# Two-layer attention and expert kernel: reordered attention border, statistics and gates moved between engines, filler products

### Which function is being tuned?

```python
x = x + tanh(g_xattn[0]) * retention(layernorm(x), ctx)          # layer 0
x = x + tanh(g_ffn[0])   * experts(layernorm(x), Wg, W_in, W_out)  # 8 experts, top 2, capacity 640
x = x + tanh(g_xattn[1]) * attention(layernorm(x), ctx, ctx, Wq.., padding)  # 16 blocks, causal
x = x + tanh(g_ffn[1])   * experts(layernorm(x), gate_w, w1, w2)   # 8 experts, top 2, silu
...
def _layernorm(x, axis=-1, eps=1e-05):
    m = jnp.mean(x, axis=axis, keepdims=True)
    v = jnp.var(x, axis=axis, keepdims=True)
    return (x - m) / jnp.sqrt(v + eps)
...
logits = jnp.einsum('td,ed->te', xt, gate_w)
w_topk, sel = jax.lax.top_k(logits, K)          # K = 2
w_topk = jax.nn.softmax(w_topk, axis=-1)
```

### What was edited?

The layer norm's statistics of quad 2 ahead of the second expert layer move from VectorE to ScalarE (`row_sums`: a sum by `Identity` and a squared sum by `Square`, four activations each). The gate values, a softmax of two, move from VectorE to GpSimd (difference, times the root) and ScalarE (Exp, Ln, Exp, two scalings). Their transfer is issued ahead of the last quad's rows. ScalarE copies the last two context quads out before its table load and its weight split; VectorE joins quad 0 before it takes the last value gates. In the border loop `row_terms` and `highest` stand ahead of `chosen`, and the last step is written out on its own. TensorE gets 16 products without a reader behind the values.

```diff
+        tg2 = sb("tg2", [P, 1])
+        sums = sb("sums", [P, QB])
...
-            sp.wait_ge(gate_rows_ready, 1)
-            sp.dma_start(tiles(xn_rows[1], 0, NB)[:, :, D:DG], gate_rows[:, :, :]).then_inc(gate_out, 16)
+                if q == NQ - 2:
+                    sp.wait_ge(gate_rows_ready, 1)
+                    sp.dma_start(tiles(xn_rows[1], 0, NB)[:, :, D:DG], gate_rows[:, :, :]).then_inc(gate_out, 16)
...
+            gate_step = (NQ - 1) * K + 1
+            pool.wait_ge(oh_ready, 2)
+            pool.tensor_tensor(rr[:, 0, :], top[:, :, 1], top[:, :, 0], ALU.subtract).then_inc(pool_chain, 1)
+            pool.wait_ge(pool_chain, gate_step)
+            pool.wait_ge(sd_ready, VAR[3, NQ - 1])
+            pool.tensor_tensor(rr[:, 0, :], rr[:, 0, :],
+                               rstd[:, place(3, 0):place(3, NQ), :].rearrange("p q b -> p (q b)"), ALU.mult)\
+                .then_inc(e_arg, 1)
...
+            context_out(2)
+            context_out(3)
             act.preload_act_table_set("natural_log_exp_and_others")
...
             split1(win_in[1], 16, win_hi[1], piece_in)
-            context_out(2)
-            context_out(3)
...
-            for t in range(NQ):
+            for t in range(NQ - 1):
                 rows_turned(t)
                 if t >= 1:
                     exponents(t - 1)
-                if t + 1 < NQ:
-                    root(2, t + 1)
-                else:
-                    root(3, 0)
+                root(2, t + 1)
                 queries_out(t)
-                if t + 1 < NQ:
-                    normalise(2, t + 1, xn[:, 0])
-                else:
-                    last_norm(0)
+                normalise(2, t + 1, xn[:, 0])
                 if t >= 1:
                     shares_turned(t - 1)
+            root(3, 0)
+            rows_turned(NQ - 1)
+            exponents(NQ - 2)
+            last_norm(0)
+            queries_out(NQ - 1)
+            shares_turned(NQ - 2)
             root(3, 1)
+            last_norm(1)
             exponents(NQ - 1)
             shares_turned(NQ - 1)
-            last_norm(1)
-            for q in (NQ - 2, NQ - 1):
-                root(3, q)
-                last_norm(q)
-
-            part_part(1)
+
+            def row_sums(q):
+
+                act.wait_ge(pv_used, q + 1)
+                m = place(3, q)
+                junk = flat(xT[:, :, :]).rearrange("p (b d) -> p b d", b=QB)
+                for b in range(QB):
+                    ins = act.activation(junk[:, b, :], xs[:, q * QB + b, :], ACT.Identity,
+                                         accum_out=sums[:, b:b + 1])
+                ins.then_inc(sum_ready, 1)
+                act.wait_ge(sum_ready, 1)
+                act.activation(mv[:, m, :, 0], sums[:, :], ACT.Copy, scale=1.0 / D).then_inc(mean_ready, 1)
+                act.wait_ge(mean_ready, 1)
+                for b in range(QB):
+                    ins = act.activation(junk[:, b, :], xs[:, q * QB + b, :], ACT.Square, scale=-1.0,
+                                         bias=mv[:, m, b, 0:1], accum_out=mv[:, m, b, 1:2])
+                ins.then_inc(square_ready, 1)
+                act.wait_ge(square_ready, 1)
+                root(3, q, scale=1.0 / D)
+
+            row_sums(NQ - 2)
+            root(3, NQ - 1)
+            last_norm(NQ - 2)
             act.wait_ge(e_arg, 2)
             act.activation(rr[:, 1, :], rr[:, 0, :], ACT.Exp).then_inc(e_ready, 1)
+            act.wait_ge(e_ready, 2)
+            act.activation(rr[:, 2, :], rr[:, 1, :], ACT.Ln, bias=c("ones")[:, 0:1]).then_inc(e_ready, 1)
+            act.wait_ge(e_ready, 3)
+            act.activation(rr[:, 3, :], rr[:, 2, :], ACT.Exp, scale=-1.0).then_inc(e_ready, 1)
+            act.wait_ge(e_ready, 4)
+            act.activation(gate_rows[:, :, 0], rr[:, 3, :], ACT.Copy, scale=tg[:, 3:4])
+            act.activation(gate_rows[:, :, 1], rr[:, 3, :], ACT.Identity, scale=tg2[:, :], bias=tg[:, 3:4])\
+                .then_inc(gate_rows_ready, 1)
+            last_norm(NQ - 1)
+            part_part(1)
...
-                    if layer == 1 and n == 2:
-                        gate_values()
...
             value_gates(2)
-            value_gates(3)
...
             joined(0)
+            value_gates(3)
             values_joined(2)
             coefs(2, 0)
-            for t in range(NQ):
-                if t + 1 < NQ:
-                    joined(t + 1)
+            for t in range(NQ - 1):
+                joined(t + 1)
                 if t >= 2:
                     attended(t - 2)
-                if t + 1 < NQ:
-                    coefs(2, t + 1)
-                else:
-                    coefs(3, 0)
+                coefs(2, t + 1)
                 if t == 0:
                     values_joined(3)
+                row_terms(t)
                 if t >= 2:
                     norm_stats(3, t - 2)
-                    chosen(t - 2)
-                row_terms(t)
                 highest(t)
                 if t >= 1:
                     shares(t - 1)
                     mixed_logits(t - 1)
-            coefs(3, 1)
+                if t >= 2:
+                    chosen(t - 2)
+            coefs(3, 0)
+            attended(NQ - 3)
+            norm_stats(3, NQ - 3)
+            chosen(NQ - 3)
+            row_terms(NQ - 1)
+            coefs(3, NQ - 3)
+            highest(NQ - 1)
+            shares(NQ - 2)
+            mixed_logits(NQ - 2)
             attended(NQ - 2)
             chosen(NQ - 2)
             shares(NQ - 1)
             mixed_logits(NQ - 1)
             chosen(NQ - 1)
             one_hots(1)
-            norm_stats(3, NQ - 2)
             attended(NQ - 1)
             norm_stats(3, NQ - 1)
             coefs(3, NQ - 2)
...
             coefs(3, NQ - 1)
-            gate_diff()
             maps(1, smi[:, 2, :])
...
             values(2)
             values(3)
+            for n in range(16):
+                pe.matmul(PA[:, 0, 0:P], ident, decay, start=True, stop=True)
```

More of the change, by code:

```diff
@@ L260, in build @@
         var_ready, sd_ready = sem("var_ready"), sem("sd_ready")
+        sum_ready, mean_ready, square_ready = sem("sum_ready"), sem("mean_ready"), sem("square_ready")
         ln_ready, root2_ready = sem("ln_ready"), sem("root2_ready")
@@ L547, in gate1 @@
                 pool.tensor_tensor(at, xg1[j % 2][:, D + 1:D + 2], second[:, j:j + 1], ALU.mult)                    .then_inc(pool_chain, 1)
-                pool.wait_ge(pool_chain, (NQ - 1) * K + j + 1)
+                pool.wait_ge(pool_chain, gate_step + j + 1)
                 pool.tensor_tensor(at, at, xg1[j % 2][:, D:D + 1], ALU.add).then_inc(slot_gate_ready, 1)
@@ L591, in _, with root @@
             act.wait_ge(cf_in, 16)
-            def root(n, q):
-                act.wait_ge(var_ready, VAR[n, q])
+            def root(n, q, scale=1.0):
+                if (n, q) != (3, NQ - 2):
+                    act.wait_ge(var_ready, VAR[n, q] - ((n, q) == (3, NQ - 1)))
                 m = place(n, q)
-                act.activation(lnv[:, m, :], mv[:, m, :, 1], ACT.Ln, bias=c("eps")).then_inc(ln_ready, 1)
+                act.activation(lnv[:, m, :], mv[:, m, :, 1], ACT.Ln, bias=c("eps"), scale=scale).then_inc(ln_ready, 1)
                 act.wait_ge(ln_ready, VAR[n, q])
@@ L974, in _ @@
                 choose(q)
[L976 to L988, removed]
             def one_hots(layer):
@@ L1094, in masks @@
                 dve.tensor_copy(ident16[:, :], ident).then_inc(pad_ready, 1)
+                link(dve.tensor_scalar(tg2[:, :], tg[:, 3:4], -2.0, None, ALU.mult))
                 dve.wait_ge(mask_in, 16)
```

### Where does the old version spend its time?

One profiled execution on the slowest core, in us unless ns is written; L12 is line 12 of the kernel. 1 busy time (PEld: TensorE's weight loads), 2 busy tenths in 40 slices (PEclk: granted clock), 3 DMA queues, 4 the chain that ended last, 5 costly groups with the idle time before them and its releaser, 6 DMA issues.

```text
span 607.4 us, 12186 instructions
## 1 busy us (share of the span) xinstructions
PE 536.6 (88%) x3567; PEld 484.5 (80%) x3572; DVE 332.7 (55%) x817; ACT 303.5 (50%) x645; POOL 227.1 (37%) x256
## 2 busy tenths in 40 slices
PE   2889899999999999778990399999999999999991
PEld 1677799999999999757770288989898989898981
DVE  2878735665566555374778744445534454444520
ACT  3655436664666554326554235445644554545530
POOL 2300664445444633230000133535443445343531
PEclk9786789999999999689996589999999999999997
DMA  8944343344434442440123144544443445342231
GB/s 260 368 165 139 79 152 127 107 164 147 147 99 176 143 151 91 162 138 2 36 93 131 37 157 99 123 108 104 106 111 107 109 104 111 104 114 35 36 44 18
DMA packets 51726, 71.43 MB, mean 118 GB/s; under 512 B 7056, under 2 KB 43408, under 8 KB 51696
## 3 DMA queue, kind: packets, MB, share of 16 engines
q1 hardware_dynamic: 40752, 50.31, 25.5%
q0 software_dynamic: 10944, 20.76, 15.6%
HBM read 50.72 MB, written 20.33 MB: 117 GB/s over the span
## 4 chain that ended last, share of the span: by engine, by line
PE 67%; DVE 17%; issue 6%; ACT 4%; DMA 2%; SPq 1%; DVEq 1%; POOL 0%; POOLq 0%; ACTq 0%
PE PA L1542 24%; PE PD L1542 21%; PE PC L1542 8%; PE PC L1743 3%; DVE stats L886 3%; PE PB L1399 2%; PE PD L1399 2%; PE PB L1554 2%; DVE ys L1038 2%; DVE xs L1173 1%; DVE wlo L1159 1%; PE PB L1725 1%; PE PA L1399 1%; DMA xs<-x 1%; DVE xs L1209 1%
## 5 line engine op out<-in xcount | busy, mean ns | idle before, releaser
L1542 PE MATMUL PD<-whi,hhi 128*128 128x256 f32 x420 | 122.8, 292 | 0.0
L1542 PE MATMUL PD<-wlo,hhi 128*128 128x256 f32 x420 | 118.6, 282 | 0.0
L1542 PE MATMUL PD<-whi,hlo 128*128 128x256 f32 x420 | 118.6, 282 | 0.0
L554 POOL DMA_INDIRECT out<-ys,row_o x35 | 55.8, 1595 | 107.3 <-DVE ys L1350 107.0
L1542 PEld LDWEIGHTS PD<-whi,hhi 128*128 128x128 f32 x420 | 79.9, 190 | 0.6
L1542 PEld LDWEIGHTS PD<-wlo,hhi 128*128 128x128 f32 x420 | 80.1, 191 | 0.0
L1542 PEld LDWEIGHTS PD<-whi,hlo 128*128 128x128 f32 x420 | 80.1, 191 | 0.0
L844 ACT ACTIVATE hhi<-PC 128x512 fp32r<-128x512 f32 x70 | 38.0, 595 | 67.8 <-PE PC L1743 67.8
L534 POOL DMA_INDIRECT xg<-xn_rows,row_x x38 | 39.2, 1031 | 84.8 <-DMA xn_rows<-gate_rows 68.1
L481 POOL DMA_INDIRECT xg<-xn_rows,row_x x45 | 45.6, 1014 | 66.5 <-DVEq L1024 39.5
L839 ACT ACTIVATE xT<-PA 128x512 f32<-128x512 f32 x72 | 42.2, 598 | 50.4 <-PE PA L1542 49.4
(11 more groups left out here) (250 smaller groups left out, 1256.1 us busy)
## 6 DMA issues: line engine op xcount, KB each, us to landing
raw<-w SPq DMA_DIRECT2D x16, 1024.0 KB
raw<-L_ffn_W_in SPq DMA_DIRECT2D x8, 1024.0 KB
raw<-L_ffn_W_out SPq DMA_DIRECT2D x8, 512.0 KB, 3.5
y_rows<-ys SPq DMA_DIRECT2D x8, 512.0 KB, 7.9
xn_rows<-xn SPq DMA_DIRECT2D x8, 512.0 KB, 3.4
xs<-x SPq DMA_DIRECT2D x4, 512.0 KB, 6.2
cx<-ctx SPq DMA_DIRECT2D x4, 512.0 KB, 7.2
ys<-y_rows SPq DMA_DIRECT2D x4, 512.0 KB, 4.3
```

The lines of the kernel that those rows point to most:

```text
L554: pool.indirect_dma_start(out, bass.IndirectOffsetOnAxis(ap=row_o[:, j:j + 1], axis=0), ys[:, j % 2, :], None, compute_op=ALU.add).then_in ...
L1542: mm = pe.matmul(dst, a[k], b[k], start=(first and k == 0 and a is lhs_hi and b is rhs_hi), stop=(last and k == n - 1 and a is lhs_lo))
```

### How fast was the old version?

| | before |
|---|---|
| median of 3 runs | 607.72 us (605.91 to 611.14) |
| the profiled execution, its time | 609.38 us |
| its span in the profile | 607.4 us |
| mean granted TensorE clock, share of full speed | 0.926 |
| busy TensorE matmul / VectorE / ScalarE / GpSimd | 536.6 / 332.7 / 303.5 / 227.1 us |
| border: last product of the first expert loop to the first hidden product of the second | 242.6 to 348.6 us |

### What was predicted before the run?

The prediction took the border, one chain handed between VectorE and TensorE, to bound the time, with both expert loops unchanged. Gains of 3 + 1 + 1.2 + 3.6 = 8.8 us gave 599.0 us, range 593.0 to 604.5.

### Did it help?

The edit saved 1.7% of the run time.

The kernel after takes 598.90 us (median of 4 runs, 596.09 to 599.40) against 608.14 us before: a ratio of 0.983, 95% interval 0.980 to 0.986, so 9.2 us less. The profiled execution of the kernel after took 598.61 us, its span in the profile is 596.8 us, against 607.4 us before. First the page of the kernel after: its span, the busy time of the engines, the granted clock in 40 slices and the shares of the chain that ended last.

The account below looks back on a forecast made before the run.

Parts of the forecast that it names:

- The border is one chain, and what leaves it leaves the time: Border between the expert loops: VectorE and TensorE hand on one chain; work removed from it saves its time, 8.8 us summed.
- The start: Start of the border: with context copies first and quad 0 joined before the last gates, joining begins about 3 us earlier.
- Clock and filler: Quad 0's query products: less idle time and filler give back up to 1.7 us, filler may cost 1; counted 1 us.
- The middle: Middle of the border: TensorE's 1.18 us wait for quad 2's row terms goes, as they precede the statistics; 1.2 us.
- The end: Last scores to row numbers: VectorE loses statistics, gate values and smaller steps, 3.6 us; earlier gates' transfer counted as nothing.
- The strongest way to the other side: End of the border: late ScalarE sums and gate steps delay VectorE, last rows land after row numbers; 610 us, no separate chance.

### Why was the prediction right?

The forecast was 599.0 us with a range of 593.0 to 604.5 us; measured were 598.90 us, 9.2 us less than before. The main cause is that the border between the two expert loops became 9.8 us shorter (105.99 to 96.21 us in the profiled executions). It has three parts: the earlier start (the context copied out ahead of ScalarE's table load and weight split, quad 0 joined ahead of the last value gates) together with the filler products, 4.8 us (measured by adding these two alone to the kernel before, which then took 603.38 us against 607.56 us); the statistics and gate values taken off VectorE at the end, 3.9 us (measured by putting them back alone: 602.29 us against 598.90 us); and the border loop's new order with the row terms ahead, 0.9 us (the stage that holds it takes 24.15 us in a run with the earlier start and the filler, and 23.27 us in one that has the new order besides). They add up to 9.6 us. The sizes in the border are those of one profiled execution each; the medians give 4.2 and 3.4 us for the first two parts.

That forecast and measured time agree to 0.1 us is luck: the sum of the gains was 8.8 us, 9.2 us were measured, and the kernel before ran at 608.14 us here, not at the 607.72 us known at the forecast. In the border the gain was 9.8 us; the forecast lacked a term of 1.5 us, which smaller terms that came out lower offset in part.

- *The border is one chain, and what leaves it leaves the time.* Right. With the statistics of quad 2, the gate values and their transfer alone put back as they were, the border grew by 3.9 us and the time by 3.4 us (602.29 against 598.90 us), and every other stage of the border stood within 0.02 us.
- *The start: 3 us earlier.* The first turn of quad 0's rows came 3.27 us earlier, but the forecast had only one of its terms. It had the joining of quad 0 begin when its rows land; that came true and was worth 2.6 us. It did not have the joining's own length: the eight steps took 3.38 us instead of 4.91 us, because GpSimd's share of the joining no longer runs beside them. Some of this went to the filler, which kept TensorE from the turn until 0.5 us after the normalised rows were there, and 0.3 us to the last value gates, which now stand behind the joining. No run tells the earlier copies and the earlier joining apart. The Trainium skill, "GPSIMD Engine Reference", § 1 Specifications, says that GpSimd shares its SBUF interfaces with VectorE and contends with VectorE instructions that have two SBUF inputs; the trace agrees, with 1.27 us for three such steps alone and 1.99 us for three beside GpSimd in the kernel after.
- *Clock and filler: 1 us net.* Right as a difference of the two traces: the query products of quad 0 went from 5.40 to 3.70 us, and the filler held the turn back by some 0.5 us. The reason given for it failed in one step. The forecast put the lower clock down to the 3.13 us wait for the copied context, and counted on a shorter wait to help. In the kernel before the clock had come back from that wait (1.00 from 260 to 265 us) when it fell for the query products. With the start moved and no filler, the wait for the context was 0.24 us, and the turn and the query products were slow all the same (1.97 and 5.19 us). The wait that mattered is the one ahead of the first turn: 2.18 us before, 2.74 us with the start moved, 3.46 us in the kernel after without its filler. Behind the last of these the granted clock was 0.50 from 260 to 265 us, the turn and the query products took 8.68 us instead of 4.74 us, and the border was 4.0 us longer (in the medians 2.4 us: 601.34 against 598.90 us). To the kernel before the filler alone gave nothing measurable (608.47 against 607.56 us, 0.7 us of border). Beside the moved start it gave 3.3 us of border (104.48 against 101.16 us; in the medians, each against the kernel before on its chip, 4.2 us instead of 2.8 us less). In these traces it keeps most of what the earlier start gains, and is not a small extra. The Trainium skill, "TensorE: Matmul & The Clock Gate", Part 1, says that "the default state is throttled, and activity releases the throttle"; the trace agrees as far as the filler goes: products without a reader kept the granted clock at 1.00 from 255 to 270 us.
- *The middle: 1.2 us.* Measured 0.9 us. The 1.18 us wait for VectorE's row terms is gone, and the next one, for ScalarE's copy of the turned shares behind its normalising, ends 0.25 us after TensorE is free.
- *The end: 3.6 us, with the earlier gates' transfer worth nothing.* Measured 3.9 us. With only the transfer's old order put back, the kernel took 597.39 us against 598.90 us, no loss, and the first gather still waited for VectorE's row numbers. The parts on VectorE that the forecast named (statistics, gate difference, gate values) make 3.5 us in the run that put them back. ScalarE had the room that the forecast gave it: the sums of quad 2 and their root were done at 313.1 us, over 4 us before VectorE asked for that root.
- *The strongest way to the other side, ScalarE late and the rows landing last,* did not come about: the first gather in the kernel after is released by the row numbers.

### What carries over to other kernels?

Where two engines hand one chain to and fro, price a step by what it holds up, and then look at what TensorE does in the wait that is left: moving work earlier can lengthen the next wait and lose the gain to the lower clock, as the earlier start without the filler did here (of 3.9 us at the first turn, 1.5 us were left at the end of the border). Fill such a wait with products that nobody reads only as far as it lasts, and test the filler together with the move, since here it was worth 0.7 us of border without it and 3.3 us with it, in one execution each. Moving work from a busy engine to an idle one paid in full because the idle one finished well before it was asked.

### What did the runs show of the hardware that was not expected?

- The granted clock fell without a wait worth the name. In the kernel after it was 1.00 up to 246 us and fell to 0.50 by 250 us (0.62 over the stretch from 245 to 250 us), while TensorE ran the 32 value-gate products, each of 8 columns, and the first of the values behind a wait of 0.24 us; in the kernel before with the start moved and the filler added it was 0.50 in the same stretch.
- The same wait does not always bring the same fall. Behind the 1.18 us wait for the row terms the clock was 0.66 from 295 to 300 us in the kernel before with only the start moved, without a filler (1.69 us lost), and 1.00 in the kernel before. So one execution is too few to price a stage that holds such a wait.
- An activation with a sum over the row comes with a second instruction: 0.19 us to read the sum, beside 0.40 to 0.51 us for the activation itself, whose end it overlaps. The eight of quad 2 with the mean took 4.1 us of ScalarE (308.44 to 312.50 us), against 1.79 us for VectorE's statistics; it paid because ScalarE was free.
